# Adaptive-norm transformer block on 8 cores: post-processing and gating of a pair moved within the pipeline, last step rewritten

### What is the reference?

```python
# x: 8 batches x 512 tokens x 128; 16 heads; one modulation vector set per batch
h = layernorm(x) * (1 + ca) + sa
x = x + ga * causal_attention(h)               # latent keys of width 64, 16 heads
h = layernorm(x) * (1 + cb) + sb
x = x + gb * ffn(h)
# ffn: a recurrence over the batches (they are its time steps, T = 8), one state per token
def step(c, xt):
    ft = sigmoid(xt @ wf.T + c @ uf.T + bf)
    it = sigmoid(xt @ wi.T + c @ ui.T + bi)
    gt = tanh(xt @ wc.T + c @ uc.T + bc)
    return ft * c + it * gt
h = tanh(x @ wo.T + c_final @ uo.T + bo)       # needs the state after the last batch
```

### What does the change do?

Pair k is post-processed in step 2k+2, in which its second batch is weighed, and gated in step 2k+3; before, these were steps 2k+3 and 2k+4. The copy of the weighed values to Y stands earlier in ScalarE's order for this. Pair 2 is post-processed in step 6 and no longer in the last step. In the last step the order of TensorE, ScalarE and VectorE is new: groups 2 and 3 are gated ahead of or around the weighing of batch 7, only batch 7 is post-processed behind it, and the unused products are fewer before the last weighing (2 of 256 columns) and more behind it (1 of 256 and 8 of 512 columns). Gates of group 3 take a bank of psA and those of group 4 a bank of psB.

```diff
@@ -183,7 +183,7 @@
 
         def gate_bank(g):
 
-            return psG[:, :] if g < 3 else psB[:, g - 3]
+            return psG[:, :] if g < 3 else psA[:, 0] if g == 3 else psB[:, 0]
 
         def gates_of(b):
             g = min(b // 2, 3) if b < B - 1 else 4
@@ -192,11 +192,11 @@
 
         def post_of(s):
 
+            return (s - 2) // 2 if s >= 2 and s % 2 == 0 else None
+
+        def gates_in(s):
+
             return (s - 3) // 2 if s >= 3 and s % 2 else None
-
-        def gates_in(s):
-
-            return (s - 4) // 2 if s >= 4 and s % 2 == 0 else None
 
         def z_bank(n):
 
@@ -316,7 +316,7 @@
                     normalise(s + 5)
                 if s < B - 1 and post_of(s) is not None:
                     power2(post_of(s))
-            for g in range(2, 5):
+            for g in range(3, 5):
                 power2(g)
 
         @block.scalar
@@ -423,6 +423,8 @@
                     high_keys(s + 4)
                 if k is not None and k > 0:
                     gate_act(2 * k - 1)
+                if has(s - 1):
+                    copy_y(s - 1)
                 if gk is not None:
                     modulate2(gk)
                 if has(s):
@@ -433,8 +435,6 @@
                     exp(s, 3)
                 if has(s + 4):
                     high_queries(s + 4)
-                if has(s - 1):
-                    copy_y(s - 1)
                 if gk is not None:
                     gate_act(2 * gk)
                 if has(s):
@@ -446,16 +446,15 @@
                             .then_inc(S["gate_done"], 1)
             exp(B - 1, 0)
             exp(B - 1, 1)
-            gate_act(3)
+            modulate2(2)
+            copy_y(B - 2)
             exp(B - 1, 2)
-            copy_y(B - 2)
+            gate_act(4)
             exp(B - 1, 3)
             exp(B - 1, 4)
-            modulate2(2)
-            copy_y(B - 1)
-            gate_act(4)
             modulate2(3)
             gate_act(5)
+            copy_y(B - 1)
             gate_act(6)
             modulate2(4)
             gate_act(7)
@@ -722,25 +721,20 @@
                     set_state()
                 if 0 <= s < 3:
                     split_biases(s)
-            update(3)
-            invert(2)
-            scale(2)
-            residual(2)
-            norm_stats2(2)
             norm_apply2(2)
             invert(3)
             scale(3)
             residual(3)
             norm_stats2(3)
+            update(4)
             norm_apply2(3)
+            update(5)
             invert(4)
             scale(4)
-            update(4)
             residual(4)
             norm_stats2(4)
-            update(5)
+            update(6)
             norm_apply2(4)
-            update(6)
             update(7)
             for n in range(0, PAIRS, 2):
                 two = slice(n, n + 2)
@@ -875,7 +869,7 @@
             def gate_biases(g):
 
                 _, n = GROUPS[g]
-                if g < 3:
+                if g <= 3:
                     pe.wait_ge(S["h2_done"], g + 1)
                 else:
                     pe.wait_ge(S["exp_done"], B_ITEMS * B)
@@ -1040,45 +1034,40 @@
 
                 b = B - 1
                 scores(b, 0)
-                weigh(b - 1, 0, range(UNITS))
-                keep_clock_late(256)
+                turn2(2)
                 scores(b, 1)
-                finish_gates(3)
-                weigh(b - 1, 1, range(UNITS))
-                keep_clock_late(256)
+                for kb in range(NT):
+                    end = weigh(b - 1, kb, range(UNITS))
+                end.then_inc(S["pv_done"], 1)
+                gate_biases(2)
+                gate_inputs(2)
                 scores(b, 2)
-                weigh(b - 1, 2, range(UNITS))
-                weigh(b - 1, 3, range(UNITS)).then_inc(S["pv_done"], 1)
-                turn_y(2)
+                finish_gates(4)
+                turn_y(3)
                 keep_clock_late(256)
                 scores(b, 3)
                 output_inputs(0)
                 output_inputs(1)
+                scores(b, 4)
                 keep_clock_late(256)
-                scores(b, 4)
+                finish_gates(5)
+                turn2(3)
                 weigh(b, 0, range(UNITS))
-                turn_y(3)
                 weigh(b, 1, range(UNITS))
-                keep_clock_late(256)
-                turn2(2)
                 weigh(b, 2, range(UNITS))
                 weigh(b, 3, range(UNITS)).then_inc(S["pv_done"], 1)
-                gate_biases(2)
-                gate_inputs(2)
-                keep_clock_late(256)
-                turn_y(4)
-                keep_clock_late(256)
-                finish_gates(4)
-                keep_clock_late(256)
-                turn2(3)
                 gate_biases(3)
                 gate_inputs(3)
                 keep_clock_late(256)
-                finish_gates(5)
+                turn_y(4)
+                finish_gates(6)
+                for _ in range(4):
+                    keep_clock_late(512)
                 gate_biases(4)
                 output_inputs(2)
-                finish_gates(6)
                 gate_state(7, False)
+                for _ in range(4):
+                    keep_clock(psB[:, 1], 512)
                 turn2(4)
                 gate_inputs(4, True).then_inc(S["g_made"], 1)
                 output_inputs(3)
```

### What does the profiler show before the change?

One profiled execution on the slowest core, in us unless ns is written; L12 is line 12 of the kernel. 1 busy time (PEld: TensorE's weight loads), 2 busy tenths in 40 slices (PEclk: granted clock), 3 DMA queues, 4 the chain that ended last, 5 costly groups with the idle time before them and its releaser, 6 DMA issues.

```text
span 143.7 us, 3271 instructions; the slowest of 8 cores (141.2 to 143.7 us)
## 1 busy us (share of the span) xinstructions
PE 120.6 (84%) x1210; PEld 95.1 (66%) x1210; DVE 89.8 (63%) x360; ACT 56.1 (39%) x120; POOL 47.8 (33%) x45
## 2 busy tenths in 40 slices
PE   7589896799697998989989965899996999995880
PEld 2156593777465685876876962798884889684750
DVE  6647439329797989959968759635876014665023
ACT  2101235153241665464465551235445465421111
POOL 8491643945829176364372005000001000111000
PEclk9999999779999999999999998579999999999555
DMA  3993058846796764538138308000000000000002
GB/s 101 215 318 116 2 178 222 281 137 140 218 213 188 175 193 153 115 146 193 33 146 215 143 14 219 3 5 0 2 7 0 7 0 7 0 0 0 5 0 73
DMA packets 8032, 15.03 MB, mean 105 GB/s; under 512 B 784, under 2 KB 1488, under 8 KB 8016
## 3 DMA queue, kind: packets, MB, share of 16 engines
q1 hardware_dynamic: 7440, 13.27, 32.5%
q10 hardware_dynamic: 576, 1.55, 4.3%
HBM read 10.30 MB, written 4.46 MB: 103 GB/s over the span
## 4 chain that ended last, share of the span: by engine, by line
PE 58%; DVE 25%; issue 5%; ACT 5%; DMA 5%; SPq 0%; DVEq 0%
PE psM L755 17%; PE psB L755 12%; PE psY L755 9%; PE psA L755 7%; DVE psA L503 7%; DMA W<-w 5%; PE psG L755 3%; PE psG L903 3%; DVE nmp L512 2%; DVE Qn L494 2%; PE psB L903 2%; DVE xn L612 2%; ACT Qn L360 2%; DVE bm L503 1%; PE psM L765 1%
## 5 line engine op out<-in xcount | busy, mean ns | idle before, releaser
L503 DVE CUSTOM_DVE_ANT_0 psA<-psA,causal_a 128x256 f32<-128x256 f32 x64 | 35.5, 569 | 12.8 <-PE psA L755 12.5
L378 ACT ACTIVATE P<-psB 128x512 f32<-128x512 f32 x40 | 23.8, 597 | 23.1 <-PE psB L755 22.9
L755 PE MATMUL psA<-Kst,Qst 96*128 96x256 f32 x64 | 25.4, 427 | 6.8 <-DVE bm L503 6.6
L755 PE MATMUL psB<-Qst,Kst 98*128 98x256 f32 (+3 forms) x128 | 24.2, 303 | 0.0
L755 PEld LDWEIGHTS psB<-Qst,Kst 98*128 98x128 f32 x128 | 18.5, 197 | 2.4 <-issue 1.2
L755 PEld LDWEIGHTS psA<-Kst,Qst 96*128 96x128 f32 x64 | 12.4, 197 | 10.4 <-DVE bm L503 9.7
L300 POOL TENSOR_TENSOR rstd<-varp,expo 128x1 f32<-128x1 f32 (+1 forms) x5 | 2.7, 544 | 49.6 <-DVE varp L555 49.6
L270 POOL TENSOR_TENSOR rstd<-varp,expo 128x4 f32<-128x4 f32 x8 | 8.1, 1012 | 27.3 <-DVE varp L484 27.3
L292 POOL TENSOR_TENSOR Qst<-Qn,W 96x1024 fp32r<-96x1024 f32 x8 | 15.1, 1890 | 4.4 <-PE psB L755 2.3
L755 PE MATMUL psY<-share 96*128 96x256 bf16 (+1 forms) x38 | 11.7, 383 | 1.0 <-POOL share L265 1.0
L755 PE MATMUL psY<-P,Va 128*32 128x32 f32 (+3 forms) x512 | 12.4, 248 | 0.0
(11 more groups left out here) (125 smaller groups left out, 200.8 us busy)
## 6 DMA issues: line engine op xcount, KB each, us to landing
Kst<-scratch SPq DMA_DIRECT2D x24, 256.0 KB, 4.2
scratch<-Kn SPq DMA_DIRECT2D x8, 512.0 KB, 3.6
X<-xk SPq DMA_DIRECT2D x8, 256.0 KB, 4.5
W<-w ACTq DMA_DIRECT2D x1, 768.0 KB, 10.4
W<-w ACTq DMA_DIRECT2D x1, 384.0 KB, 6.1
XO<-xo SPq DMA_DIRECT2D x1, 256.0 KB, 4.7
out<-XO SPq DMA_DIRECT2D x2, 128.0 KB, 1.8
W<-w ACTq DMA_DIRECT2D x1, 199.0 KB, 4.7
```

The lines of the kernel that those rows point to most:

```text
L378: act.activation(P[b % 2][:, i], psB[:, (B_ITEMS * b + i) % 2], ACT.Exp, scale=SCALE)\
L503: dve.tensor_tensor_reduce(o, o, causal_a[:, 512 - n:512], 1.0, LOWEST, ALU.add, ALU.max, bm[:, b % 2, i:i + 1]).then_inc(S["a_reduced"], 1)
L755: return pe.matmul(o, l, r, start=start, stop=stop)
```

### How long did it take before?

| what | before |
|---|---|
| median of 3 runs | 147.05 us (146.68 to 149.44) |
| the profiled execution | 145.92 us, span 143.7 us |
| spans of the 8 cores | 141.2 to 143.7 us |
| PE busy | 120.6 us (84%) |
| DVE busy | 89.8 us (63%) |
| ACT busy | 56.1 us (39%) |
| POOL busy | 47.8 us (33%) |
| chain that ended last | PE 58%, DVE 25%, issue 5%, ACT 5%, DMA 5% |

### Faster or slower?

Change in run time: +0.77%.

The changed kernel takes 147.44 us in the median of 20 runs (146.71 to 149.06), the kernel before 146.53 us in 20 runs beside it. The ratio is 1.0077, 95% interval 1.0057 to 1.0097: slower by 0.8%, within 2%, where 145.6 us, a gain of about 1%, had been forecast.

A forecast was written before the change was run, and what follows sets the result against it. TensorE's weighing with the VectorE reductions was taken to bound most of the kernel, TensorE starving in post-processing steps. Terms: 1.9 - 0.5 - 2.5 = -1.1 us, plus a little for the clock dip perhaps vanishing: 145.6 us, range 143.3 to 147.8.

The forecast's parts named there:

- two waits on VectorE: Last step: with gates 4 and 5 they lie ahead of the last weighing, done 11.2 us after the start (8.6 before).
- The cost of the extra gates in steps 2 to 5: Steps 2 to 5: gate products 1.06 us, transpose and wait 0.3, state update 0.6, less hidden parts; +1.9 us counted.
- The post-processing block and the early low clock: First pair's block: its 3.4 us and the clock dip move one step forward and cost the same.
- The forecast's worst case: Step 2: bias splitting meets post-processing, half clock adds some 2 us; tail filler products delay without keeping the clock; 148.0 us.
- The last step: From its start to the span's end: 24.9 us instead of 27.4, a gain of 2.5 us with one pair less.
- Step 6: Step 6: exchanges gates for one transpose of Y and one state product, -0.5 us.
- To the end of the last weighing: Last step, from its start: 11.2 us against 8.6 before, with gates 4 and 5 and VectorE waits ahead.
- From there to the final transpose: Last step, from the last weighing's end to the final transpose of normalised rows: 5.5 us.
- From there to the end: Last step, from the final transpose to the end: 9.1 us, of which full clock would save 1.4; taken as 8.2.

### Why was the prediction wrong?

**The main cause: a half-clock stretch in the last step, caused by a wait that the change puts there.** The change post-processes pair 2 in step 6, and the last step asks for its normalised rows at once, behind a single item of scores. VectorE and GpSimd were not done; TensorE stood idle for 1.39 us, the granted clock of the next stretches was 0.56 and 0.59, the weighing of batch 6 took 2.12 us instead of 1.25 and the gate products 1.71 instead of 1.06. The forecast had two waits on VectorE in this part, but no half clock behind them. With nothing changed but seven unused products of 512 columns in that wait, the kernel took 144.31 us, 0.986 of the kernel before, where the changed kernel was at 1.008. The stretch from step 6's weighing to the end fell from 31.9 to 29.2 us (33.0 before the change). The half clock thus cost 2.7 us, 1.5 up to the last weighing and 1.2 behind it, where the clock also fell later; the changed kernel lost only 0.7 us in all from step 2 on. With the wait taken away by another order instead (the weighing of batch 6 ahead of the transpose of pair 2's rows), that stretch took 29.2 us too, on seven cores of eight.

The wait by its length does not explain the fall. The kernel before had a wait of 1.35 us in step 6, with TensorE busy 0.65 of 2 us, and its clock stayed at 1.00 there on all 8 cores. Without the wait in the last step there was no half clock at that place on any core; why this wait is followed by it and the other was not stays open.

The Trainium skill, page "TensorE: Matmul & The Clock Gate", section "What's actually happening", says that the array's clock is gated by how busy it has been, and stands at 1.2 or 2.4 GHz and nothing between. The trace agrees: a weighing took 1.25 us at a granted clock of 1.00 and up to 2.29 us at 0.50, and mixed values of a window are stretches of both.

**The cost of the extra gates in steps 2 to 5: right.** The prediction counted 1.9 us more there, for the gates and state update of one more pair in steps that TensorE fills; measured between the weighings of batches 1 and 5, 41.8 became 43.7 us. With only the gates of pair 1 back in step 6, the stretch was 41.6 us. But they are no loss: the same work left step 6, and taking it back lengthened the later part. Without half clock behind the wait, the kernel with these gates early and the one with them late took 72.8 and 72.9 us from the weighing of batch 1 to the end. Moving work between steps that TensorE fills gained and lost nothing here.

**The post-processing block and the early low clock: right.** The forecast was that both move a step forward and cost the same. The negation of 1.83 us and a weighing of 2.15 us (1.90 to 2.29 by core) behind it came back one step sooner, and moving the post-processing of pairs 0 and 1 back changed the stretch by 0.2 us. The forecast's worst case was a collision with the bias splitting in step 2, which did not show, and unused products that delay the end without keeping the clock, which did (below). In both traces the negation took its 1.83 us while GpSimd's stacking of the queries ran, 1.89 us from 88.17 before (core 1) and from 79.07 after (core 5). The Trainium skill, page "SBUF — State Buffer", section "SBUF: two separate sides", tells of a port pair that a GpSimd instruction and certain VectorE instructions (in a two-port mode, or with two inputs in SBUF) can hold only one at a time, for a whole instruction. The trace agrees as far as it goes: the negation ends within 0.1 us of the stacking. No run tested that cause, or whether the negation is such an instruction.

**The last step: wrong, and this is the step that failed.** Step 6 was to give 0.5 us and the last step 2.5; together they gave 1.1, and the last step by itself became longer, 28.0 us instead of 27.4. Three terms made up its forecast of 24.9 us:
- To the end of the last weighing 11.2 us were forecast, with two waits on VectorE in them, each counted as a wait and nothing more. Measured: 13.0 us (117.49 to 130.45 on core 5). With the wait filled: 11.25 us (117.19 to 128.44 on core 3). The term that the forecast put at nothing is the 1.7 us of half clock behind the wait.
- From there to the final transpose 5.5 us were forecast; 6.1 us with and without the half clock. The rows were normalised at 135.14, but TensorE first made the products with batch 6's state (0.88 us) and four unused products of 512 columns (0.86 us).
- From there to the end 8.2 us were forecast, on the hope that the unused products hold the clock. It took 9.0 us (136.55 to 145.5): the clock fell at 137.3, behind the unused products, and the gate products took 1.54 us. With the earlier wait filled it was 7.8 us.

The sum of these is 28.0 us; with the wait filled it is 25.1, close to the forecast, as the two smaller misses (6.1 against 5.5, 7.8 against 8.2) nearly cancel. The half clock is what the forecast of the last step lacked. Some of the excess comes back ahead of it: step 6, from its weighing to the first scores of the last step, shrank from 5.65 to 3.9 us instead of by 0.5. The gate products of pair 1 (1.06 us) and batch 2's state products (0.64 us) are no longer in it, and a transpose of Y (0.45 us) is. Batch 3's state products (0.71 us) came into step 6 too, but ahead of its weighing, so they are counted in the 43.7 us above.

**Where the expected gain went.** With the wait filled, step 6 and the last step together gave 3.8 us (33.0 to 29.2), more than the 3.0 us forecast for the two. With the old steps 2 to 5 kept and only pair 2 and the last step in the new manner, they gave 1.7 us (33.0 to 31.3), and the kernel took 144.66 us, 0.992 of the kernel before. Moving the gates of pair 1 forward emptied the place that would have covered the wait in the last step: with those gates left in step 6 and batch 3's state products (0.88 us) at the start of the last step, TensorE did not wait for the rows of pair 2, and the kernel took 143.93 us (0.983), with no unused products added.

### What carries over to other kernels?

A wait of TensorE has two prices: its own length, of which some 0.55 us could be had here by another order, and a lower clock behind it (2.7 us here), which is paid by whatever comes next. Before work is moved forward out of a step, see what it covered there; where nothing useful can stand in the gap, unused products can serve. Here they did as well as an order without the wait (29.2 us both), and held the full clock up to the last weighing on all eight cores where that order held it on seven; that is one profiled execution of each.

To tell the two prices apart, fill the wait with unused products of the same length (1.51 us for 1.39 here) and change nothing else.

### What did the runs show of the hardware?

- A single wait of 1.39 us, with TensorE busy 0.61 us of 2, was followed by half clock on seven of eight cores at the next weighing; on the eighth, with the same wait, the weighing of batch 6 ran in 1.25 us and that of batch 7, behind a later wait of 0.82 us, in 2.13. With the transpose moved behind the weighing, one core of eight fell to 0.51 behind busy time of 1.18 us of 2, and core 3 with the same 1.18 us did not. The same program falls on one core and not on another.
- Nearly the same gap can pass without a fall. A wait of 1.35 us in step 6, with TensorE busy 0.65 us of 2, left the clock of the kernel before at 1.00 on all eight cores; with the new last step and the old steps 2 to 5 the same wait came with half clock on one core of eight.
- A change well ahead can move the fall of the clock at the end: with the wait at the start of the last step filled, the last gate products, 16 us later and with an unchanged order behind the wait, took 0.90 us instead of 1.54. An earlier fall in the last step is not needed for an early one at the end: with the weighing of batch 6 ahead of the transpose, and so no such wait, seven cores had full clock up to there, and theirs fell 23.4 to 23.7 us after the start of the weighing of batch 5, against 26.9 to 27.1 with unused products. Why the fall came later there is not settled.
